# The block stage of a fused Mamba and mixture-of-experts layer: output weights centred once, fused affine and residual, a new order of steps

## The edit

The output weights get their mean over the output channels subtracted once, in the first stage, and the output bias likewise; the sum of projection, bias and residual then has no mean over the channels, and the first norm's mean matmul and subtraction are left out. Scaling and gain become one VectorE operation (`scale_o`), bias and the sum into `h` another one (`add`), which leaves GpSimd. The load of `hT` from HBM is issued late in the scan and no longer after its fence. All engines get a new order and new lags in the block stage; the Ln and Exp of the norm are separate steps.

```diff
-            def __init__(self, name, src, dst, src_ok, m):
+            def __init__(self, name, src, dst, src_ok, m, centred=None):
                 self.src, self.dst, self.src_ok, self.turn = src, dst, src_ok, (self, 1)
                 self.mean, self.cent, self.sq, self.var, self.log, self.rstd, self.out = (
                     sem(f"{name}_{n}") for n in ("mean", "cent", "sq", "var", "log", "rstd", "out"))
+                self.cent = centred or self.cent
                 self.sqb, self.logb, self.rsb = m.two(T), m.two(T), m.two(T)
             def pe_mean(self, b, s):
                 pe = nc.tensor
                 pe.wait_ge(self.src_ok, b + 1)
-                freed(pe, self.turn[0].cent, b, self.turn[1])
+                freed(pe, self.cent, b, 1)
                 pe.matmul(bank[5][:, 0:T], meanm[:, :], row(self.src, b), start=True, stop=True).then_inc(self.mean, 1)
             def pe_var(self, b, s):
...
                 freed(act, self.var, b, 2)
                 act.activation(self.sqb[s], row(self.dst, b), ACT.Square).then_inc(self.sq, 1)
-            def act_rstd(self, b, s):
+            def act_log(self, b, s):
                 act = nc.scalar
                 act.wait_ge(self.var, b + 1)
+                freed(act, self.rstd, b, 2)
                 act.activation(self.logb[s], bank[6][:, 0:T], ACT.Ln, bias=vec[:, V_EPS:V_EPS + 1]).then_inc(
                     self.log, 1)
+
+            def act_exp(self, b, s):
+                act = nc.scalar
                 act.wait_ge(self.log, b + 1)
                 freed(act, self.out, b, 2)
                 act.activation(self.rsb[s], self.logb[s], ACT.Exp, scale=-0.5).then_inc(self.rstd, 1)
...
                     for k in range(NH):
                         mm = nc.tensor.matmul(bank[1][:, h:h + 1], dtw_s[:, k, h * P:(h + 1) * P],
                                               vec[:, V_DTIN + k:V_DTIN + k + 1], start=(k == 0), stop=(k == NH - 1))
+                mm = nc.tensor.matmul(bank[1][:, NH:NH + 1], meanm[:, :], vec[:, V_OUTB:V_OUTB + 1], start=True,
+                                      stop=True)
                 mm.then_inc(w_mm, 1)
                 pe.wait_ge(w_ev, NH)
                 pe.wait_ge(bias_ok, 2)
+                pe.wait_ge(fold_ok, 1)
             def rows(b, s):
                 freed(pe, bcf_ev, b, 1)
...
                 dve.wait_ge(w_mm, NH + 1)
                 nc.vector.tensor_tensor(dt_bias[:, :], bank[1][:, 0:NH], vec[:, V_DTB:V_DTB + NH],
                                         ALU.add).then_inc(bias_ok, 1)
+                nc.vector.tensor_tensor(outb_c[:, :], vec[:, V_OUTB:V_OUTB + 1], bank[1][:, NH:NH + 1],
+                                        ALU.subtract).then_inc(fold_ok, 1)
+                nc.vector.tensor_reduce(out_mean[:, :], outw_s[:, :, :], AX.X, ALU.add).then_inc(fold_ok, 1)
+                dve.wait_ge(fold_ok, 2)
+                nc.vector.tensor_scalar(out_mean[:, :], out_mean[:, :], 1.0 / P, None, ALU.mult).then_inc(fold_ok, 1)
+                dve.wait_ge(fold_ok, 3)
+                for h in range(NH):
+                    nc.vector.tensor_scalar(outw_s[:, h, :], outw_s[:, h, :], out_mean[:, h:h + 1], None,
+                                            ALU.subtract).then_inc(fold_ok, 1)
                 dve.wait_ge(negA_exp, 1)
                 nc.vector.tensor_scalar(negA[:, :, :], negA[:, :, :], -1.0, None, ALU.mult).then_inc(negA_ok, 1)
...
             setup, sp_a, sp_e, sp_l, sp_q, rows = steps_act(act)
             act.wait_ge(pads_ok, 2)
             pipelined(act, (c_e, 5), (tap, 4), (norm_in.act_square, 1), (c_l, 5), (evict, 0), (c_s, 5), (pad, 3),
-                      (norm_in.act_rstd, 1), (setup, 6), (sp_a, 6), (rows, 6), (sp_e, 6), (sp_l, 6), (sp_q, 6))
+                      (norm_in.act_log, 1), (norm_in.act_exp, 1), (setup, 6), (sp_a, 6), (rows, 6), (sp_e, 6), (sp_l, 6), (sp_q, 6))
         def start_dve(dve):
             for s in range(2):
...
             until(sp, "out", NS)
             first_rows(2)
             first_rows(3)
+            until(sp, "src", K_LOOP - 1)
+            sp.dma_start(hT, h_save).then_inc(h_back, 16)
         def scan_pe(pe):
             def base():
...
-        (z_mm, z_exp, z_log, z_sig, z_gate, yz_ok, o_mm, o_ok, aff_ok, h2_ok, wr_wide, h_back) = (
-            sem(n) for n in ("z_mm", "z_exp", "z_log", "z_sig", "z_gate", "yz_ok", "o_mm", "o_ok", "aff_ok", "h2_ok",
+        (z_mm, z_exp, z_log, z_sig, z_gate, yz_ok, o_mm, o_ok, h2_ok, wr_wide, h_back) = (
+            sem(n) for n in ("z_mm", "z_exp", "z_log", "z_sig", "z_gate", "yz_ok", "o_mm", "o_ok", "h2_ok",
                              "wr_wide", "h_back"))
         m = Scratch()
         zsig = m.two(NH, T)
...
         logit = bank[7][:, 0:T]
-        norm1, norm2 = Norm("norm_blk", oT, oT, o_ok, m), Norm("norm_moe", hT, xn, h2_ok, m)
+        norm1, norm2 = Norm("norm_blk", oT, oT, o_ok, m, o_ok), Norm("norm_moe", hT, xn, h2_ok, m)
         norm1.turn, norm2.turn = (norm2, 2), (norm1, -1)
         def block_pe(pe):
...
             def outproj(b, s):
                 pe.wait_ge(yz_ok, b + 1)
+                if b == 0:
+                    pe.wait_ge(fold_ok, 3 + NH)
                 freed(pe, o_ok, b, 1)
                 for k in range(NH):
                     mm = nc.tensor.matmul(bank[4][:, 0:T], outw_s[:, k, :], both(dtx, b)[:, k, :],
...
                     pe.wait_ge(wr_wide, 2)
                 nc.tensor.matmul(logit, wr_w[:, B - b:B - b + P], row(xn, b), start=(b == 0),
                                  stop=(b == B - 1))
-            unrolled(pe, (norm1.pe_mean, 5), (outproj, 4), (z, 0), (norm2.pe_mean, 6), (norm1.pe_var, 5),
-                      (logits, 7), (norm2.pe_var, 6))
+            unrolled(pe, (outproj, 4), (norm1.pe_var, 5), (norm2.pe_mean, 6), (z, 1), (logits, 8), (norm2.pe_var, 6))
         def block_act(act):
             nc.scalar.preload_act_table_set("natural_log_exp_and_others")
...
                 act.wait_ge(z_log, b + 1)
                 nc.scalar.activation(zsig[s], zsig[s], ACT.Exp, scale=-1.0).then_inc(z_sig, 1)
-            pipelined(act, (norm1.act_square, 5), (z_s, 1), (z_e, 0), (norm2.act_square, 6), (norm1.act_rstd, 5),
-                      (z_l, 0), (norm2.act_rstd, 6))
+            pipelined(act, (norm1.act_log, 5), (z_s, 2), (norm1.act_exp, 5), (norm2.act_square, 6),
+                      (norm1.act_square, 4), (z_e, 1), (norm2.act_log, 6), (z_l, 1), (norm2.act_exp, 6))
         def block_dve(dve):
             def made(i, ins):
...
                                                        ALU.add, ALU.mult)
                 a.then_inc(z_gate, 1)
-            def affine(b, s):
+            def scale_o(b, s):
+                dve.wait_ge(norm1.rstd, b + 1)
+                nc.vector.scalar_tensor_tensor(row(oT, b), row(oT, b), vec[:, V_LNG:V_LNG + 1], norm1.rsb[s], ALU.mult,
+                                               ALU.mult).then_inc(norm1.out, 1)
+
+            def add(b, s):
+                if isinstance(b, int) and b == 0:
+                    dve.wait_ge(h_back, 16)
                 dve.wait_ge(norm1.out, b + 1)
-                nc.vector.tensor_scalar(row(oT, b), row(oT, b), vec[:, V_LNG:V_LNG + 1], vec[:, V_LNB:V_LNB + 1],
-                                        ALU.mult, ALU.add).then_inc(aff_ok, 1)
+                nc.vector.scalar_tensor_tensor(row(hT, b), row(oT, b), vec[:, V_LNB:V_LNB + 1], row(hT, b), ALU.add,
+                                               ALU.add).then_inc(h2_ok, 1)
             def residual(b, s):
                 dve.wait_ge(o_mm, b + 1)
-                nc.vector.scalar_tensor_tensor(row(oT, b), bank[4][:, 0:T], vec[:, V_OUTB:V_OUTB + 1],
+                nc.vector.scalar_tensor_tensor(row(oT, b), bank[4][:, 0:T], outb_c[:, :],
                                                row(xn, b), ALU.add, ALU.add).then_inc(o_ok, 1)
-            pipelined(dve, (norm1.dve_scale, 6), (affine, 6), (gate, 2), (norm1.dve_center, 5), (residual, 4),
-                      (norm2.dve_center, 6), (norm2.dve_scale, 7))
+            pipelined(dve, (scale_o, 6), (add, 6), (norm2.dve_scale, 8), (gate, 3), (norm2.dve_center, 6), (residual, 4))
         def block_pool(pool):
-            def add(b, s):
-
-                if isinstance(b, int) and b == 0:
-                    pool.wait_ge(h_back, 16)
-                pool.wait_ge(aff_ok, b + 1)
-                apart(pool)
-                nc.gpsimd.tensor_tensor(row(hT, b), row(hT, b), row(oT, b), ALU.add).then_inc(h2_ok, 1)
-
             def gate_y(b, s):
                 pool.wait_ge(z_gate, b + 1)
                 apart(pool)
                 nc.gpsimd.tensor_tensor(both(dtx, b), both(dtx, b), both(xs, b), ALU.mult).then_inc(yz_ok, 1)
-            pipelined(pool, (add, 6), (gate_y, 2))
+            pipelined(pool, (gate_y, 4))
...
         def _(sp):
             start_sync(sp)
             scan_sync(sp)
-            sp.wait_ge(stage_done[1], 4)
```

(7 more changed lines are left out.)

## What the kernel has to compute

```python
o = y * (z * jax.nn.sigmoid(z)) @ out_w.T + out_b + res      # res = layernorm(h), what the block was given
mu = jnp.mean(o, axis=-1, keepdims=True)
var = jnp.mean(jnp.square(o - mu), axis=-1, keepdims=True)
return (o - mu) / jnp.sqrt(var + 1e-05) * ln_g + ln_b
...
h = h + block(_layernorm(h, axis=-1), ...)
h = h + experts(_layernorm(h, axis=-1), ...)
```

## Baseline

| | us |
|---|---|
| median of 3 runs | 731.15 (728.33 to 735.19) |
| the profiled execution, its time | 732.45 |
| the profiled execution, its span | 730.7 |
| busy in the span: PE / DVE / ACT / POOL | 513.2 / 447.3 / 340.3 / 314.9 |
| block stage in the trace | from 354.3 to about 454.3 |

### One profiled run, no edit

The page is one execution under the profiler, slowest core; times in us unless marked ns, Lnnn a source line. Parts: engine busy times, 40 slices in busy tenths (PEclk is TensorE's granted clock), DMA queues, the critical chain, the costliest instruction groups (busy, mean ns, idle before and its releaser), DMA issues. The chain is left out here.

```text
span 730.7 us, 7864 instructions
## 1 busy us (share of the span) xinstructions
PE 513.2 (70%) x1998; PEld 327.9 (45%) x1999; DVE 447.3 (61%) x1034; ACT 340.3 (47%) x678; POOL 314.9 (43%) x261
## 2 busy tenths in 40 slices
PE   3999887551545366688788886556798979797781
PEld 2766564330323122233455553434465646474651
DVE  0469999977999999995355563466543424333111
ACT  1689999972433314453678764221222222223230
POOL 4000000002655546854143331121658787787875
PEclk9999999985555568998899998555899999999997
DMA  5413452527220306500300000833123323233323
GB/s 173 143 33 90 142 142 68 202 76 243 88 107 8 135 11 229 201 28 0 124 1 0 1 0 8 276 112 115 42 27 46 42 45 41 45 41 49 38 37 29
DMA packets 45696, 59.16 MB, mean 81 GB/s; under 512 B 10166, under 2 KB 38508, under 8 KB 44892
## 3 DMA queue, kind: packets, MB, share of 16 engines
q1 hardware_dynamic: 27552, 39.86, 16.5%
q0 software_dynamic: 12976, 17.99, 12.3%
q10 hardware_dynamic: 5132, 0.89, 0.7%
HBM read 38.25 MB, written 20.47 MB: 80 GB/s over the span
## 5 line engine op out<-in xcount | busy, mean ns | idle before, releaser
L1679 POOL DMA_INDIRECT out<-xs,work x64 | 100.7, 1574 | 28.0 <-issue 18.9
L1160 POOL TENSOR_TENSOR work<-dtx,work 128x544 f32<-128x544 f32 x16 | 20.3, 1267 | 169.4 <-DMA work<-bc_head 169.4
L1756 ACT ACTIVATE xs<-psum,vec 128x512 f32<-128x512 f32 x64 | 43.9, 687 | 102.8 <-PE psum L1708 101.3
L1656 DVE TENSOR_SCALAR_CACHE_REDUCE work<-psum,first 128x272 f32<-128x272 f32 x64 | 32.0, 500 | 87.6 <-PE psum L1649 87.6
L1669 POOL DMA_INDIRECT work<-x_rows,work x64 | 62.1, 971 | 30.4 <-issue 15.5
L1718 PEld LDWEIGHTS psum<-dt,xs 128*128 128x128 f32 x512 | 68.1, 209 | 3.3 <-issue 0.5
L1718 PE MATMUL psum<-dt,xs 128*128 128x128 f32 x512 | 68.0, 291 | 0.1
L816 PE MATMUL psum<-work,ident 128*128 128x272 f32 x64 | 34.9, 700 | 42.2 <-POOL work L1181 42.2
L889 ACT ACTIVATE psum<-first,vec 128x544 f32<-128x544 f32 (+1 forms) x28 | 24.9, 888 | 80.3 <-DVE first L1021 80.2
L1708 PE MATMUL psum<-work,dt 128*128 128x512 f32 x128 | 59.8, 593 | 0.8 <-DVE work L1659 0.8
L1649 PE MATMUL psum<-first,work 128*128 128x273 f32 x128 | 43.1, 433 | 10.2 <-DVE work L1639 8.9
(11 more groups left out here) (232 smaller groups left out, 1182.6 us busy)
## 6 DMA issues: line engine op xcount, KB each, us to landing
first<-patches_in SPq DMA_DIRECT2D x16, 432.0 KB, 3.5
dt<-w_in SPq DMA_DIRECT2D x2, 2048.0 KB, 10.0
dt_tab<-dt SPq DMA_DIRECT2D x16, 255.0 KB, 3.3
dt_tab<-dtx SPq DMA_DIRECT2D x16, 255.0 KB, 3.9
work<-bc_tab SPq DMA_DIRECT2D x8, 510.0 KB, 6.7
h_save<-work SPq DMA_DIRECT2D x1, 2176.0 KB, 7.8
work<-bc_head SPq DMA_DIRECT2D x2, 1088.0 KB, 10.5
work<-h_save SPq DMA_DIRECT2D x1, 2176.0 KB, 8.8
```

What stands on the lines that cost most here:

```text
L1679: pool.indirect_dma_start(out, bass.IndirectOffsetOnAxis(ap=idx[:, i:i + 1], axis=0), oute[u % 2][:, j, :], None, compute_op=ALU.add).then ...
L1756: nc.scalar.activation(hid[u % 2][:, f, :], bank[f][:, 0:UNIT], ACT.Gelu, bias=vec[:, V_B1 + u // 2 * FT + f:V_B1 + u // 2 * FT + f + 1]). ...
```

## Measured

The kernel now needs 2.8% less time.

The changed kernel took 712.2 us (median of 4, 705.9 to 713.7) against 731.0 for the kernel before, a ratio of 0.9724 with a 95% interval of 0.9678 to 0.9770: faster. The profiled execution of the changed kernel took 705.9 us, with a span of 704.2 us.

A forecast was written before the change was run, and what follows sets the result against it. The prediction took a ring of waits between engines as the bound, with no engine full. Gains of 10 us (steady part) and 4 us (tail), against 1.5 us of folding, made net 12 to 13 us: 718.5 us, range 709 to 727.

The forecast's parts named there:

- its two main terms: Block stage: 10 us gained in some eleven full turns, and 4 us in four turns of the tail.
- That the stage stands between fences and its gain reaches the end whole: Block stage between two fences: its saving reaches the end whole; scan, routing and expert work keep their operations.
- That a ring of waits ends last, and that no engine is full: Steady part, 5.5 us a batch: engine-to-engine waits end last; PE busy 4.8 us, ACT 4.3, DVE 3.2, POOL 2.1.
- What the ring goes through: Block stage: scale waits 1.18 us for ACT, then affine, GpSimd's add (0.77 us), then the second norm's mean.
- What the new lags do: Block stage: first norm's scale uses a result of the turn before; each variance matmul finds its squares early; no size.
- A turn of 4.6 us, a gain of 10 us in eleven turns: Steady part: a turn falls from 5.5 to 4.6 us, 0.9 us gained in each of some eleven full turns.
- The floor of 4.3 us: Steady part: what ACT and PE each need a turn, PE's being 4.83 x 8/9 after one of nine mean pairs goes.
- The tail at 4 us: Tail, gates done: a turn falls from 4.43 to 3.5 us without affine, POOL hop and mean; four turns, 4 us.
- The folding of the weights, 1.5 us: First stage: five small VectorE operations, none dearer than 0.44 us, cost about 1.5 us with their waits.
- That the early load saves nothing: Residual load before the change: issued at 354.3, took 8.8 us, first used at 371.3, so loading early saves nothing.
- The danger named, that PE with less to do loses its clock: Block stage: at clock 0.76, PE's 4.3 us become 5.7 a turn, about 736 us with folding; slower: chance 0.05.

The follow-up runs named there:

- the second occasion: The changed kernel timed once more with no edit, against the kernel before: 707.2 us against 734.4, ratio 0.9621 (0.9557 to 0.9686).

## Afterwards

### Why the prediction was right, and which of its steps were not

The main cause of the gain is the new order and lags of the steps. With every operation of before kept and only the order and lags changed (the early load and the split of Ln and Exp came along), the kernel took 718.9 us against 731.9 (ratio 0.9819, interval 0.9742 to 0.9895) and the block stage 84.1 us where it had taken 99.9. With every operation of the change kept and only the old order put back, it took 732.3 against 734.4 (0.9975, 0.9933 to 1.0017): no gain. Once the order lets PE be the limit, centring the weights, with the turn of lag that it saves, brings 8 us more of the stage (84.1 to 76.1), and the fused operations 1 to 2 us.

The forecast was 718.5 us with a range of 709 to 727. The median of 712.2 lies in it; the second occasion's 707.2 lies just below. The sign and the kind of cause were right; that the total fell into the range is in part luck, as its two main terms, below, came to 24.7 us together where 14 were forecast.

- **That the stage stands between fences and its gain reaches the end whole**: right. In the profiled executions it fell from 99.9 to 74.9 us, and what follows stayed at 275 us (275.0 and 274.7).
- **That a ring of waits ends last, and that no engine is full**: right, and the new order and lags broke it. PE went from 86% to 97% busy in the steady part, ACT from 78% to 98%.
- **What the ring goes through**: wrong in a part. The forecast led it from the scale through affine and GpSimd's sum straight to the second norm's mean, and counted the removal of affine and sum as gain. The trace of the kernel before has two more steps in it, the gate and the matmul of z. From a scale at 391.50 to the next at 396.99, behind the affine:

```profile
392.31 0.90 DVE L1357 SCALAR_TENSOR_TENSOR dtx<-psum,vec,work 128x272 f32 x2
392.69 0.76 POOL L1381 TENSOR_TENSOR work<-work,dt  x1 [3.30 <-DVE dt L1364]
393.27 1.19 PE L1290 MATMUL psum<-xn,inw_s 128*128 128x272 f32 x4 [0.19 <-DVE dtx L1357]
394.29 0.62 PE L237 MATMUL psum<-work,meanm 128*128 128x272 f32 x2
395.05 0.44 DVE L263 TENSOR_TENSOR xn<-work,psum 128x272 f32 x1 [1.08 <-PE psum L237]
395.69 0.43 ACT L249 ACTIVATE work<-xn 128x272 f32 x1 [0.19 <-DVE xn L263]
```

  The gate (L1357) stands behind the affine, the matmul of z (L1290) waits for the gate, the mean (L237) stands behind that matmul in TensorE's list, the square (L249) waits for the mean's subtraction (L263), and the first norm's Ln and Exp stand behind that square in ACT's list; the next scale waits for them. GpSimd's sum (L1381) ended at 393.45, 0.84 us before the mean began: it had slack. The affine (0.42 us) lay in the ring, but the change put the sum (0.50 us) in its place, so nothing was gained there: in the old order without affine and GpSimd's sum a turn still took 5.49 us. With both put back into the new order, and GpSimd's product of gate and y ahead of that sum, the kernel took 709.5 us (ratio 0.9671, 0.9584 to 0.9758), as fast as the changed one.
- **What the new lags do**: right in the main. That the first norm's scale uses a result of the turn before was so already (lags 6 and 5 in both kernels). Among what moved are z, the gate and the first norm's square, by one turn each; the second mean now stands ahead of the matmul of z on TensorE, and the first norm's Ln ahead of the second norm's square on ACT. Which of these moves does it was not tested one by one. Only the first norm's variance finds its square early: in the second norm (at 397.30 in the trace after) the weight load still waited 0.35 us for the square.
- **A turn of 4.6 us, a gain of 10 us in eleven turns**: the mechanism was right, the size too small. A turn fell from 5.36 to 4.03 us, 14.6 us in eleven turns. The floor of 4.3 us was read from busy time in a window with waits, where each operation's whole duration counts. Back to back they overlap: two squares, each listed at 0.42 us, start 0.32 us apart (384.76 and 385.08). ACT was busy 45.85 us for 106 operations in the steady part before and 43.30 for 110 after; TensorE took 0.27 us a matmul in the window of the forecast (29.00 us for 109) and 0.25 after (43.05 for 171). So the floor was about 3.9 us a turn for both engines (43.05 / 11 and 43.30 / 11), and of the 0.3 us of stall put on top of it about 0.1 came.
- **The tail at 4 us**: the turn was forecast well (3.5 us; it is 3.55, after 4.43), but the tail behind the last gate fell by 10.1 us, from 24.3 to 14.2. With the operations of before in the new order, where four scales of the first norm still follow the last gate, it took 18.5 us. Without the first mean the scale can run three turns behind the gate and not four (lags 6 and 3; before, 6 and 2), so one turn fewer follows: 15.2 us with the fusion undone, 14.2 in the changed kernel. The forecast had left that turn out of its count.
- **The folding of the weights, 1.5 us**: its VectorE operations run from 42.6 to 43.8 us in the trace, 1.2 us. They lie in time in which VectorE had been idle: its next operation waits for ACT and came at 45.96 us before and 46.13 after. What the folding costs the whole kernel was not separated: it is less than the start of the stage moves between two executions of the changed kernel (353.7 and 356.5 us).
- **That the early load saves nothing**: not separated by a run. The load is now issued at 326.7 us, and the first sum comes at 366.4, with no idle time ahead of it for the load. Issued at the start of the stage, 353.7, a load of 8.8 us would also have been there in time. The kernel with the old order kept the early load and gained nothing.
- **The danger named, that PE with less to do loses its clock**: did not come. The granted clock is 1.00 through the steady part; PE lost work but also lost its waits, and its busy share rose.

In sum the terms for the steady part and the tail were 10.7 us too small together (14.6 + 10.1 against 10 + 4), which the measured medians, 18.8 us faster and on a second occasion 27.2, show in part: they also hold what lies ahead of the stage, whose start moves between executions (353.7 us in the profiled one of 705.9 us, 356.5 in one of 709.0).

### What to carry to other kernels

Before counting what an operation saves, follow one item from one occurrence of a step to its next and write down which engine waits for which: if that ring is longer than any engine's busy time, taking work out beside it brings nothing (0.9975 here), while a new order and new lags, which break it, brought 15.8 of 25 us of the stage without taking anything out. A step that is ready early must not stand behind a late one in its engine's list: one swapped pair on an engine that was a third busy cost over 40 us here (753.7 and 709.5 us). A floor read from busy time in a stretch with waits was too high here (4.3 us for 3.9), since back-to-back operations overlap.

### What the runs showed of the hardware

VectorE operations with both inputs in SBUF (the memory that holds the tiles; PSUM is the one that TensorE writes) stood still while GpSimd ran a product or sum that had begun before them. From the timeline of VectorE in the kernel with the old operations in the new order, the sum first on GpSimd; then that of GpSimd:

```profile
403.11 1.60 DVE L275 TENSOR_TENSOR xn<-xn,work 128x272 f32<-128x272 f32 x1
```

```profile
403.08 1.33 POOL L1394 TENSOR_TENSOR dtx<-dtx,xs  x1
```

The multiplication takes 0.43 us elsewhere; here it ends at 404.71, 0.30 us after GpSimd's product (404.41). In the same kernel with the product first there are two such cases in a turn:

```profile
401.93 0.93 DVE L275 TENSOR_TENSOR dt<-dt,work 128x272 f32 x1
...
404.05 0.60 DVE L275 TENSOR_TENSOR xn<-xn,work 128x272 f32 x1
```

```profile
401.21 1.35 POOL L1394 TENSOR_TENSOR dtx<-dtx,xs  x1 [1.41 <-DVE dtx L1366]
403.59 0.76 POOL L1389 TENSOR_TENSOR work<-work,dt  x1 [1.04 <-DVE dt L1373]
```

They end at 402.86 and 404.65, again 0.30 us after GpSimd's operations (402.56 and 404.35). Operations that read one input from PSUM are not touched: the subtraction at 400.98 and the residual at 401.33 in that turn took their usual 0.44 and 0.49 us. The Trainium skill, "SBUF — State Buffer", section "Who interferes with whom", states that a VectorE instruction with two SBUF inputs contends with a GpSimd instruction that reads SBUF, and that the port pair they share is an exclusive lock; the trace agrees, with the 0.30 us each time. It goes the other way too: where, in the kernel with the sum first, the product began in the same instant as that multiplication (409.57), the multiplication took its usual 0.43 us and the product 1.62 us instead of 1.33. In one turn of the changed kernel the product runs from 399.66 to 401.00, while VectorE is at its two operations that read PSUM, and the next scale starts at 401.15, so the wait is hidden; in the kernel before it was hidden too (the product from 398.98 to 400.33, VectorE's next operation at 400.54). What this alone is worth was not measured.
